# Delta of a selective scan by one softplus straight from PSUM, and the first half's backward sums placed before the expert layer's end

### What does this kernel compute?

```
x = x + LN(attention(LN(x)));  x = x + LN(experts(LN(x)))
# state-space layer, on z = LN(x): E = 256 channels, N = 16 states
x = silu(conv4(rms(z) @ in_w.T) + conv_b)
delta = softplus(x @ Wd1.T @ Wd2.T + Wd2_b)         # E channels x tokens
B = x @ WB.T;  C = x @ WC.T;  A = -exp(A_log)
h_l = exp(delta_l * A) * h_{l-1} + (delta_l * x_l) * B_l
y_l = sum_n h_l[:, n] * C_l[n]
x = x + LN(z + ((y + x*W_D) * silu(skip)) @ out_w.T)
x = x + LN(experts(LN(x)))
```

### Which lines change?

Part 8 of the preparation now makes delta by one Softplus of ScalarE per half, from PSUM with the bias into mdl, after a load of softplus's table; the other ScalarE and VectorE steps of the old formula go, and their tiles and semaphores (left out below). Part 9 on VectorE is now what the end of part 11 was, the product mdx. On VectorE the suffix sums stand ahead of the first mixture's last "end" steps, and mdx of the first group between them. The powers of the summed states go to PSUM banks 6 and 7 instead of 1 and 4, the TensorE matmuls that only keep it busy ("warm", 37 of them) write bank 1 instead of 7, and some waits follow from that.

```diff
--- before.py
+++ after.py
...
 HEADS, HD = 16, 8
-EXP_LN, SILU = "natural_log_exp_and_others", "silu_and_others"
+EXP_LN, SILU, SOFTPLUS = "natural_log_exp_and_others", "silu_and_others", "softplus"
 E0, H0 = 16, 64
...
         ('sprep', 0, 3), ('silu', 0, 1, 6), ('sprep', 0, 4), ('sprep', 0, 6), ('sprep', 0, 7), ('silu', 0, 1, 7),
-        ('silu', 0, 1, 8), ('sprep', 0, 8), ('sum', 0, 1), ('sprep', 0, 9), ('moe_result', 0, 1), ('sprep', 1, 0),
+        ('silu', 0, 1, 8), ('sprep', 0, 8), ('sum', 0, 1), ('moe_result', 0, 1), ('sprep', 1, 0),
         ('sprep', 1, 2), ('power', 0), ('power', 1), ('power', 2), ('power', 3), ('split', 1, 0), ('power', 4),
         ('power', 5), ('sprep', 1, 4), ('power', 6), ('power', 7), ('power', 8), ('sprep', 1, 7), ('sprep', 1, 6),
         ('power', 9), ('power', 10), ('power', 11), ('power', 12), ('power', 13), ('sprep', 1, 8), ('power', 14),
-        ('sprep', 1, 9), ('power', 15), ('C', 1), ('B', 0), ('decay', 0), ('B', 1), ('B', 2), ('decay', 1),
+        ('power', 15), ('C', 1), ('B', 0), ('decay', 0), ('B', 1), ('B', 2), ('decay', 1),
         ('split', 1, 1), ('B', 3), ('split', 1, 2), ('split', 1, 3), ('split', 1, 4), ('decay', 2), ('B', 4),
...
         ('product', 0, 1, 5), ('sprep', 0, 3), ('product', 0, 1, 6), ('weigh', 0, 1, 5), ('weigh', 0, 1, 6),
-        ('sprep', 0, 6), ('product', 0, 1, 7), ('weigh', 0, 1, 7), ('product', 0, 1, 8), ('sprep', 0, 8),
-        ('sprep', 0, 9), ('end', 1, 1, 0), ('sprep', 0, 10), ('end', 1, 1, 1), ('sprep', 0, 11), ('suffix',),
+        ('sprep', 0, 6), ('product', 0, 1, 7), ('weigh', 0, 1, 7), ('product', 0, 1, 8), 
+        ('suffix',), ('end', 1, 1, 0), ('sprep', 0, 9), ('end', 1, 1, 1), 
         ('weigh_row', 0), ('gather', 0), ('gather', 1), ('gather', 2), ('weigh_row', 3), ('gather', 3), ('gather', 4),
         ('gather', 5), ('weigh_row', 6), ('gather', 6), ('sprep', 1, 6), ('gather', 7), ('gather', 8),
-        ('weigh_row', 9), ('gather', 9), ('gather', 10), ('gather', 11), ('sprep', 1, 9), ('gather', 12),
-        ('gather', 13), ('sprep', 1, 10), ('gather', 14), ('sprep', 1, 11), ('gather', 15), ('scan', 0), ('output', 0),
+        ('weigh_row', 9), ('gather', 9), ('gather', 10), ('gather', 11), ('gather', 12),
+        ('gather', 13), ('sprep', 1, 9), ('gather', 14),  ('gather', 15), ('scan', 0), ('output', 0),
         ('scan', 1), ('scan', 2), ('scan', 3), ('output', 2), ('output', 3), ('scan', 4), ('scan', 5), ('scan', 6),
...
         ('sprep', 0, 5), ('row', 0, 1, 6), ('block', 0, 1, 8), ('sprep', 0, 7), ('row', 0, 1, 7), ('down', 0, 1, 5),
-        ('down', 0, 1, 6), ('down', 0, 1, 7), ('down', 0, 1, 8), ('B', 0, 0), ('result', 0, 1), ('warm', 2, 7, 2),
-        ('warm', 3, 7, 2), ('warm', 32, 7, 2), ('sprep', 1, 1), ('sprep', 1, 3), ('B', 0, 1), ('B', 0, 2),
+        ('down', 0, 1, 6), ('down', 0, 1, 7), ('down', 0, 1, 8), ('B', 0, 0), ('result', 0, 1), ('warm', 2, 1, 2),
+        ('warm', 3, 1, 2), ('warm', 32, 1, 2), ('sprep', 1, 1), ('sprep', 1, 3), ('B', 0, 1), ('B', 0, 2),
         ('sprep', 1, 4), ('B', 0, 3), ('B', 0, 4), ('sprep', 1, 5), ('B', 0, 5), ('B', 0, 6), ('B', 0, 7), ('B', 0, 8),
...
         S_PREP, S_B, S_C, S_SUM = ((2, 0), (3, 5)), (0, 2), (1, 4), (6, 7)
-        S_SKIP, S_DEC, S_POWER = S_B, S_PREP[1], S_C
+        S_SKIP, S_DEC, S_POWER = S_B, S_PREP[1], S_SUM
 
...
                 pool.wait_ge(MAM["delta_x_ready"], 2)
-                if j == 0:
-                    pool.wait_ge(F[0]["block_added"], GROUPS * BLK0)
                 pool.wait_ge(MAM["power_ready"], 2 * n + 2)
...
                 if part == 8:
-                    table(EXP_LN)
-                    if due(g):
-                        act.wait_ge(MAM["rounded_ready"], 2)
-                        act.wait_ge(MAM["exp_added"], 2)
+                    table(SOFTPLUS)
                     for h in range(2):
                         act.wait_ge(MAM["d2_ready"], 2 * g + h + 1)
-                        act.activation(mab[:, h, :], bank(S_PREP[g][1 - h]), ACT.Abs, bias=bd2[:, h:h + 1])\
-                           .then_inc(MAM["abs_ready"], 1)
-                        act.wait_ge(MAM["abs_ready"], 2 * g + h + 1)
-                        act.activation(mab[:, h, :], mab[:, h, :], ACT.Exp, scale=-1.0).then_inc(MAM["exp_ready"], 1)
-                    if g == 1:
-                        act.wait_ge(F[0]["weighted_ready"], GROUPS * PAIRS)
-                        for h in range(2):
-                            act.wait_ge(MAM["exp_ready"], 2 * g + h + 1)
-                            act.activation(bank(S_SUM[h]), mab[:, h, :], ACT.Identity, bias=one[:, 0:1])\
-                               .then_inc(MAM["plus_ready"], 1)
-                        for h in range(2):
-                            act.activation(bank(S_PREP[g][1 - h]), bank(S_PREP[g][1 - h]), ACT.Relu, bias=bd2[:, h:h + 1])\
-                               .then_inc(MAM["relu_ready"], 1)
-                if part == 9:
-                    table(EXP_LN)
-                    for h in range(2):
-                        act.wait_ge(MAM["exp_ready"], 2 * g + h + 1)
-                        if g == 1:
-                            act.wait_ge(MAM["rounded_ready"], 2 * g + h + 1)
-                        act.activation(mlog[:, h, :] if g == 0 else bank(S_SUM[h]), mab[:, h, :], ACT.Ln, bias=one[:, 0:1])\
-                           .then_inc(MAM["log_ready"], 1)
+                        act.activation(mdl[:, g, h, :], bank(S_PREP[g][1 - h]), ACT.Softplus, bias=bd2[:, h:h + 1])\
+                           .then_inc(MAM["delta_ready"], 1)
 
...
                         if n == SUMMED[0]:
-                            act.wait_ge(F[0]["product_ready"], GROUPS * BLK0)
+                            act.wait_ge(F[0]["weighted_ready"], GROUPS * PAIRS)
+                            act.wait_ge(F[0]["yT_copied"], GROUPS)
                         else:
                             act.wait_ge(MAM["half_gathered"], 2 * SUMMED[SUMMED.index(n) - 1] + 2)
                         power_to = bank(S_POWER[h])
                     else:
                         j = PRODUCTS.index(n)
-                        if j < DECAYS:
-                            act.wait_ge(F[0]["block_added"], GROUPS * BLK0)
                         if due(j - DECAYS + 1):
...
                                       ALU.subtract).then_inc(MAM["bc_part_ready"], 1)
-                if part == 8:
-                    if due(g):
-                        dve.wait_ge(MAM["delta_ready"], 2 * g)
-                    for h in range(2):
-                        dve.wait_ge(MAM["abs_ready"], 2 * g + h + 1)
-                        dve.tensor_scalar(mxb[:, h, :], bank(S_PREP[g][1 - h]), bd2[:, h:h + 1], 0.0, ALU.add, ALU.max)\
-                           .then_inc(MAM["d2_copied"], 1)
                 if part == 9:
-
-
-                    for h in range(2):
-                        dve.wait_ge(MAM["exp_ready"], 2 * g + h + 1)
-                        if g == 0:
-                            dve.tensor_scalar(mw[:, h, :], mab[:, h, :], 1.0, 1.0, ALU.add, ALU.subtract)\
-                               .then_inc(MAM["rounded_ready"], 1)
-                            dve.wait_ge(MAM["d2_copied"], h + 1)
-                            dve.tensor_tensor(mxb[:, h, :], mxb[:, h, :], mab[:, h, :], ALU.add).then_inc(MAM["exp_added"], 1)
-                        else:
-                            dve.wait_ge(MAM["plus_ready"], h + 1)
-                            dve.scalar_tensor_tensor(mw[:, h, :], bank(S_SUM[h]), 1.0, mab[:, h, :],
-                                                     ALU.subtract, ALU.subtract).then_inc(MAM["rounded_ready"], 1)
-                if part == 10:
-                    for h in range(2):
-                        dve.wait_ge(MAM["rounded_ready"], 2 * g + h + 1)
-                        if g == 0:
-                            dve.wait_ge(MAM["exp_added"], h + 1)
-                            r = dve.tensor_tensor(mxb[:, h, :], mxb[:, h, :], mw[:, h, :], ALU.subtract)
-                        else:
-                            dve.wait_ge(MAM["log_ready"], 2 * g + h + 1)
-                            r = dve.tensor_tensor(mxb[:, h, :], bank(S_SUM[h]), mw[:, h, :], ALU.subtract)
-                        r.then_inc(MAM["delta_partly_ready"], 1)
-                if part == 11:
-                    for h in range(2):
-                        dve.wait_ge(MAM["delta_partly_ready"], 2 * g + h + 1)
-                        if g == 0:
-                            dve.wait_ge(MAM["log_ready"], h + 1)
-                        else:
-                            dve.wait_ge(MAM["relu_ready"], h + 1)
-                        rest = mlog[:, h, :] if g == 0 else bank(S_PREP[g][1 - h])
-                        dve.tensor_tensor(mdl[:, g, h], rest, mxb[:, h, :], ALU.add).then_inc(MAM["delta_ready"], 1)
                     for h in range(2):
...
                 dve.wait_ge(MAM["delta_x_ready"], 2)
-                if n == SUMMED[0]:
```

(23 more changed lines are left out.)

### What did one profiled run look like?

How to read it: one execution, slowest core, us unless ns; L and a number is a source line. 1 busy time by engine, 2 the same in 40 slices (tenths; PEclk the granted TensorE clock), 3 DMA queues, 4 the chain that set the end, 5 groups by cost and what they waited for, 6 DMA issues and landing times.

```text
span 284.3 us, 3328 instructions; the slowest of 8 cores (273.0 to 284.3 us)
## 1 busy us (share of the span) xinstructions
PE 251.1 (88%) x834; PEld 142.6 (50%) x834; DVE 215.1 (76%) x474; ACT 170.3 (60%) x360; POOL 169.1 (60%) x163
## 2 busy tenths in 40 slices
PE   7899889999999996975635998999999999999991
PEld 2356448655665442422112344444556756677860
DVE  4588888978878589598898999999773664553644
ACT  2556765549754753999975677596213714476642
POOL 4479582215110026669969999999741006678972
PEclk9999999999999999985555688888888888888886
DMA  4880000000000044000000000000000002122101
GB/s 88 231 217 25 0 1 0 0 3 0 0 1 2 0 103 147 2 0 0 0 1 1 0 0 0 0 0 0 2 1 0 1 6 94 70 82 83 30 0 38
DMA packets 6473, 8.75 MB, mean 31 GB/s; under 512 B 2163, under 2 KB 5043, under 8 KB 6454
## 3 DMA queue, kind: packets, MB, share of 16 engines
q1 hardware_dynamic: 6454, 8.53, 10.9%
HBM read 8.27 MB, written 0.26 MB: 30 GB/s over the span
## 4 chain that ended last, share of the span: by engine, by line
PE 41%; ACT 11%; DVE 8%; issue 5%; POOL 3%; POOLq 0%; ACTq 0%; DVEq 0%
PE PS L1741 8%; PE PS L1632 5%; DVE mh L1416 5%; PE PS L1547 4%; PE PS L1551 4%; PE PS L1548 4%; ACT mpow L994 4%; PE PS L1471 3%; PE PS L1731 2%; ACT L736 2%; PE PS L1609 2%; PE PS L1630 1%; POOL mdB L672 1%; ACT PS L994 1%; PE PS L1627 1%
## 5 line engine op out<-in xcount | busy, mean ns | idle before, releaser
L1731 PE MATMUL PS<-mparts,pickr 128*128 128x512 f32 x48 | 28.6, 667 | 16.8 <-DVE mdB L1388 12.1
L865 ACT ACTIVATE silu<-PS 128x512 f32<-128x512 f32 x40 | 23.6, 596 | 28.3 <-PE PS L1551 28.2
L1291 DVE TENSOR_TENSOR hidden<-PS,silu 128x512 f32<-128x512 f32 x40 | 27.3, 686 | 16.8 <-PE PS L1551 7.5
L1547 PE MATMUL PS<-z,wsplit 128*128 128x512 f32 x80 | 39.4, 492 | 0.4 <-ACT silu L865 0.3
L1416 DVE TENSOR_TENSOR_SCAN mh<-PS,entry,mdB 128x512 f32<-128x512 f32 x32 | 38.4, 1261 | 1.2 <-POOL mdB L684 1.2
L684 POOL TENSOR_TENSOR mdB<-mdx,ys 128x1024 f32<-128x1024 f32 x16 | 37.4, 2363 | 2.0 <-DVE mdx L1367 1.4
L1300 DVE TENSOR_TENSOR hidden<-PS,hidden 128x512 f32<-128x512 f32 x38 | 25.8, 688 | 13.7 <-PE PS L1609 13.4
L1551 PE MATMUL PS<-z,wsplit 128*128 128x512 f32 x80 | 33.3, 416 | 0.0
L1548 PE MATMUL PS<-z,wsplit 128*128 128x512 f32 x80 | 33.3, 416 | 0.0
L1741 PE MATMUL PS<-mP,ident 128*128 128x512 f32 x60 | 33.1, 703 | 0.0
L672 POOL TENSOR_TENSOR mdB<-mpow,mdx 128x1024 f32<-128x1024 f32 x12 | 28.0, 2363 | 6.1 <-ACT mpow L994 5.9
(11 more groups left out here) (203 smaller groups left out, 524.0 us busy)
## 6 DMA issues: line engine op xcount, KB each, us to landing
raw<-in_wm SPq DMA_DIRECT2D x10, 576.0 KB, 6.5
wtaps<-in_taps_wide SPq DMA_DIRECT2D x1, 512.0 KB, 4.9
X<-in_x SPq DMA_DIRECT2D x1, 256.0 KB, 6.6
out_x<-X SPq DMA_DIRECT2D x2, 128.0 KB, 1.9
X<-in_x SPq DMA_DIRECT2D x1, 192.0 KB, 4.0
wqkv<-in_wqkv SPq DMA_DIRECT2D x1, 192.0 KB, 4.3
raw<-in_wm SPq DMA_DIRECT2D x1, 192.0 KB, 2.4
wskip<-in_wskip SPq DMA_DIRECT2D x1, 128.0 KB, 5.5
```

The source lines that it names most:

```text
L1291: dve.tensor_tensor(buf["hidden"][:, kk % HIDDEN, :], bank(M_UP[kk % 2]), buf["silu"][:, kk % 2, :], ALU.mult)\
L1547: mm(dst, w[0], x[:, 0], start=start, stop=False)
L1731: return mm(bank(k), pickr[:, j:j + 1].to_broadcast([P, P]), mparts[:, g, :], start=True, stop=True)
```

### How long did it take before?

| what | value |
|---|---|
| device time, three runs | 279.29, 279.42, 285.85 us, median 279.42 us |
| span of the profiled execution, slowest core (3) | 284.3 us, mean granted TensorE clock 0.853 |
| the same execution, core 1 | 275.3 us, clock 0.930 |
| busy on core 3: PE, DVE, ACT, POOL | 251.1, 215.1, 170.3, 169.1 us |
| core 1, 125 to 152 us: busy PE, DVE, ACT, POOL | 13.71, 24.06, 22.20, 21.53 us of 27.00 |
| core 1, granted clock 112-125, 125-152, 152-172, 172-192 us | 0.87, 0.61, 0.76, 1.00 |
| core 1: second group's transposed copy on ScalarE, first power | 113.17 us, 113.75 us |
| core 1: first scan of the second group | 152.38 us |

### What happened to the run time?

Change in run time: +1.0%.

The changed kernel is slower: ratio of the times 1.0103, 95% interval 1.0055 to 1.0151. The executions that the ratio compares took 276.88 to 279.42 us before and 280.74 to 282.11 us after; 278.4 us had been forecast.

What follows compares the result with a forecast made beforehand. A ScalarE, GpSimd and VectorE loop over sixteen states was taken to pace the kernel there; +0.3 - 0.3 - 1.1 = -1.1 us at the first scan, nearly whole at the end, gave 278.4 us (276.8 to 280.2, 8 in 10).

Steps and rivals of the forecast that it cites:

- mdx goes ahead of gather 14: VectorE's back part: mdx before gather 14, so first input product at about 148.9 instead of 150.00 us; -1.1 us.
- the extra load: Front, ScalarE: 1.28 us table load before first power; GpSimd's first product 116.46 to about 117.7; +0.5, then +0.3 left.
- some work goes: Back: ten ScalarE operations become two and two loads, 6.4 to 3.9 us; GpSimd's gap goes, ending about 0.3 earlier.
- The strongest way to the other side: Load's 1.28 us passes undiminished through GpSimd to first scan, softplus slower than a plain function: near 280.8 us; chance unstated.

### Why was the prediction wrong?

The main cause of the slower time is that VectorE's product mdx = delta * x of the second half, which the change lets run earlier, ran into GpSimd's products. On core 1 the pair took 4.37 us instead of 1.28, and the gather of state 14 behind it, the copy of B, the first input product and the first scan hang on it one after the other. In the changed kernel, with mdx at the same place but reading delta from PSUM instead of SBUF (two ScalarE copies put it there), the pair took 1.28 us, the first scan came 3.09 us earlier by the lowest stretch, and the median span of the cores above a mean granted clock of 0.9 was 273.3 us against 274.5 for the kernel before. A second, smaller cost is exp's table load ahead of the first power: loaded in idle time instead, it gave back 1.42 us. Against both stands what the change saves, 49.81 - 47.63 = 2.18 us by the lowest stretch from the expert layer's end to the first scan, where 47.63 us is the changed kernel with both costs taken away; 2.18 - 3.09 - 1.42 = -2.33 us is the loss there. The device time is that of the slowest core, and the highest stretch of a trace grew by more, from 50.87 to 53.90 us, 3.03 us, beside a measured ratio of 1.0103, some 2.9 us. The last point of the list is about that difference.

- That mdx goes ahead of gather 14 and the first input product so starts at about 148.9 us: this is the step that failed. The order was as read, and the copy of B was what that product waited for, but mdx was priced at the 1.28 us which it had while GpSimd stood idle. It started at 145.73 us, and each of its two instructions ended 0.55 us behind the end of the GpSimd product that was running: 1.62 and 2.82 us. The input product started at 153.00 us, 4.1 us behind the forecast, of which the wait of mdx is 3.09. In the kernel before, with its old softplus and no load added, moving mdx and the addition ahead of it before gather 14 also stretched the pair, to 2.57 us on core 4.
- The Trainium skill states the mechanism under "SBUF — State Buffer", "Who interferes with whom": a VectorE instruction with two SBUF inputs contends with a GpSimd instruction that reads SBUF, while one with at most one SBUF input, outside certain modes, does not. The trace agrees on both counts: two SBUF inputs, 1.62 and 2.82 us; one in PSUM, 0.68 us each; and the gathers beside them 0.69 us.
- That the extra load puts the first GpSimd product at 117.7 us and 0.5, then 0.3 us of it is left: this term was mis-sized. The load was there, 1.28 us, but the first product started at 117.16 us, since the small GpSimd operations on the path ahead of it had become shorter (below). The delay was thought to sink into a wait of ScalarE of 0.81 us. On core 1 it did: the exponential behind that wait began at 126.11 us instead of 126.19. But in the trace before only two of the eight cores had this wait (0.81 and 0.65 us), those on which eight TensorE matmuls from about 113.5 us on had taken 5.2 to 5.4 us instead of 3.7. On the lowest cores the load counts in full, 1.42 us with what it moves. And core 1 lost later what it had kept: GpSimd's product of state 10 began at 135.17 us instead of 133.81, behind TensorE matmuls at the lower granted clock (last point), and 0.3 us had been forecast there.
- That some work goes was judged rightly: GpSimd's gap before state 14 went, and two softplus took 1.27 us, like two exponentials. But on core 1 GpSimd ended the last of these products 0.94 us later (149.55 instead of 148.61 us) and not 0.3 us earlier.
- Under "ScalarE: Activation LUTs", "What ACT_TABLE_LOAD costs", the Trainium skill has about 1283 ns for a load, and with a drain about 2.66 us for every switch to a different set. Every load of these traces takes 1.28 us, but the whole switch is no longer than that: the load at 113.16 us begins as the operation before it ends, and the first power begins at 114.46 us.
- The strongest way to the other side that was named, the load going through whole with a slow softplus, to 280.8 us, came near the measured time, but by the wrong cause: the load costs 1.42 us on the lowest cores against 3.09 for mdx, and softplus was not slow.
- A part that nobody forecast is scatter between cores. In the changed kernel's trace the stretch is 52.14 to 52.19 us on four cores and 53.12 to 53.90 us on the other four; before, it was 49.81 to 49.98 us on six and 50.71 and 50.87 on two. On the four long ones of the changed kernel four TensorE matmuls, from 123.3 to 126.5 us on (their rows for cores 1 and 4 stand at the end), took 3.20 to 3.78 us, as the granted clock had fallen ahead of them or while they ran, and on the four short ones 1.98 us. In the two kernels with exp's load ahead of the first power (the changed one, and the one with mdx from PSUM) they were slow on 7 of 16 cores; in the four other kernels they took 1.98 or 1.99 us on all 18 undisturbed cores. TensorE stands idle for 1.83 us shortly ahead of them on core 1 in the changed kernel, and not at all in the kernel before; but on core 4, where they ran at full clock, it stood idle as long (1.84 us). So part of this scatter seems to come with the load too, which is not shown, as no run here sets the clock, and the share of the clock in the 1% stays open.

### What carries over to other kernels?

Before an elementwise VectorE step is moved, look at what GpSimd does at its new place: the duration it had beside an idle GpSimd is no price for the new one, if both inputs lie in SBUF. Putting one input in PSUM cost ScalarE 1.10 us here, in a stretch where it waits soon after, and freed 3.09 us of the critical path. A function that needs its own table brings a load at each return to the old one (15 loads instead of 12 here, 1.28 us each), so the reload belongs in a stretch where ScalarE waits anyway.

### What did the runs show of the hardware?

GpSimd's short operations are longer too beside such VectorE work. In the kernel before, one on only 128x4 elements took 1.40 us beside VectorE's additions of two SBUF inputs; after, with a VectorE product beside it that reads PSUM, 1.01 us. No run changed this alone, but cores 0, 2, 4 and 5 of both traces with the old softplus have 1.40 or 1.41 us, and those of all four with the new one 1.01 us. GpSimd's timeline of core 1, before and after:

```profile
108.88 1.40 POOL L599 TENSOR_TENSOR mr<-vs,mhalf 128x4 f32<-128x4 f32 x1
```

```profile
108.75 1.01 POOL L598 TENSOR_TENSOR mr<-vs,mhalf 128x4 f32<-128x4 f32 x1
```

The second half's normalization, which waits for this chain, started at 110.06 us instead of 110.77: a gain of 0.7 us that had not been foreseen, and about half of what the load took. Of it, 0.57 us lies in this operation and the one behind it (0.20 us instead of 0.38). Moving VectorE work away from short GpSimd steps can be a gain of its own.

The granted clock can fall a few microseconds earlier on one core than on another in the same execution. Busy times by window of the changed kernel (PE, PEld, DVE, ACT, POOL, granted clock), first core 1, then core 4, with the TensorE timeline of core 4 last:

```profile
120.00:124.00 4.00, 2.06 (x4) 0.47 (x2) 2.98 (x9) 3.97 (x6) 4.00 (x2) 0.88 0.00 0
124.00:128.00 4.00, 3.75 (x6) 1.66 (x6) 2.85 (x9) 3.97 (x7) 2.46 (x2) 0.50 0.00 0
```

```profile
124.00:128.00 4.00, 2.24 (x6) 0.73 (x4) 4.00 (x11) 3.99 (x7) 1.66 (x2) 1.00 0.00 0
128.00:132.00 4.00, 1.05 (x2) 0.55 (x2) 3.32 (x9) 4.00 (x9) 4.00 (x2) 0.53 0.00 0
```

```profile
123.03 1.98 PE L1645 MATMUL PS<-mxs,wdbc 128*128 128x512 f32 x4 [0.54 <-ACT mxs L925]
```

On core 1 the clock was at the lower of its two levels, 1.2 GHz, from 124 to 128 us, after TensorE had been busy 2.06 of 4 us. There the same four matmuls lie on the chain that ended last for 3.78 us:

```profile
124.28 3.78 PE PS L1645 x4
128.06 0.44 PE PS L1664
```

On core 4 they run at 2.4 GHz, 1.98 us. The stretch to the first scan is 53.86 us on core 1 and 52.15 us on core 4, where these matmuls are not on that chain: matmuls off the path at full clock can come onto it at half.
